# Positions of the second token half's experts moved up in the programs of a Mamba and expert block on eight cores

### What is the reference?

```python
x = L0_attn_x                                # (8, 1024, 256)
xn = layernorm(x)
# branch 1: Mamba, 512 channels, 16 states, then a feed-forward block
xs, z = split(xn @ in_proj.T)
xs = silu(causal_conv4(xs) + conv_b)
dt_r, Bm, Cm = split(xs @ x_proj.T)          # 16, 16, 16
dt = softplus(dt_r @ dt_proj.T + dt_b)
h_t = exp(dt * A) * h_(t-1) + dt * Bm * xs   # 1,024 steps, 512 channels x 16 states
y = (sum over states of h * Cm + D * xs) * silu(z)
h = ln(y @ out_proj.T + xn)
a = ln(leaky(h @ ffn_w1.T + b1) @ ffn_w2.T + b2 + h)
# branch 2: 8 experts of 128, the best 2 of them weighted per token
gates = softmax(top2(cos(xn, centroids) + xn @ w_route.T))
hid = gelu(xn @ w1[e] + b1[e])               # first layer
f = sum over e of gates[e] * (hid @ w2[e] + b2[e])  # second layer
return x + a + f
```

### Which lines change?

Only the table of positions is changed; every instruction, tile and wait stays, and so do the loops. In scan steps, for the second token half: routing goes from 103.7 to 84.3, the first layer from 103.6-117.3 to 89.3-107.0, its gelu on ScalarE from 124.5 to 116.5; the second layer (step 184 on) stays about where it was. For the first half: the gelu goes from 56.0 to 60.0, the second layer's eight half tiles from 77 (four), 87 (two) and 92 (two) to 75.3 (four), 79.8 (one) and 81.6 (three), and the feed-forward layers of the first piece, which stood ahead of most of them, now stand behind them. The silu of the third piece goes from 76.0 to 72.0. All other positions are drawn anew, most of them by a few steps.

```diff
 SLOT = {
...
-    "pe_turn_y": ((69.6979, 71.34333), (140.22805, 142.05164, 144.1674, 151.62395)),
+    "pe_turn_y": ((70.39044, 72.00738), (141.12419, 135.62528, 146.3887, 150.95631)),
...
-    "pe_out": ((56.89292,), (141.5648, 115.01869)),
+    "pe_out": ((71.39399,), (144.64297, 144.41561)),
...
-    "pe_turn_h": ((77.2461,), (160.99693, 162.51456)),
+    "pe_turn_h": ((83.87466,), (160.76428, 159.25125)),
...
-    "pe_f1": ((77.75039, 81.00744), (161.75415, 166.27237, 171.03334, 172.4865)),
+    "pe_f1": ((87.68244, 89.13126), (162.20563, 164.74925, 169.7179, 173.62621)),
...
-    "pe_f2": ((84.58769, 69.90006), (177.36464, 152.48141, 180.36851, 162.23739)),
+    "pe_f2": ((90.22449, 87.8699), (176.26768, 155.07022, 180.10068, 134.53814)),
...
-    "pe_route": ((17.54143,), (103.69187,)),
+    "pe_route": ((-4.49041,), (84.27299,)),
...
-    "pe_m1": ((23.74829, 26.12612, 27.03352, 29.12357, 31.68666, 42.4598, 47.05678, 52.0647), (103.61316, 106.31711, 108.03205, 110.38834, 112.74196, 113.8335, 115.24158, 117.27324)),
+    "pe_m1": ((22.56333, 24.35456, 28.23464, 35.50123, 39.55356, 46.27917, 47.31191, 50.16197), (89.33758, 92.04013, 94.93135, 96.69445, 101.62731, 102.41551, 104.41494, 106.95215)),
...
-    "pe_gate": ((55.26584,), (125.99263,)),
+    "pe_gate": ((10.67993,), (113.68795,)),
...
-    "pe_m2": ((76.89773, 77.43795, 72.81929, 55.04505, 87.25417, 87.32123, 91.73946, 91.43975), (184.48942, 152.03671, 185.46818, 189.2398, 192.5179, 194.271, 195.38938, 228.96194)),
+    "pe_m2": ((75.25921, 68.43185, 53.88289, 35.14199, 79.80331, 81.59308, 62.05037, 78.68836), (180.19772, 185.65175, 179.62577, 188.25244, 192.42463, 194.21223, 196.02402, 201.59365)),
...
-    "act_silu": ((12.45,), (75.96,)),
+    "act_silu": ((10.45,), (71.96,)),
...
-    "act_soft": ((34.01,), (88.9,)),
+    "act_soft": ((34.01,), (89.9,)),
...
-    "act_m1": ((20.66823, 24.45992, 29.65143, 32.6185, 34.00571, 42.81451, 48.71726, 53.89732), (101.3454, 106.93314, 107.94275, 109.1019, 110.4674, 113.03062, 115.09366, 120.56993)),
+    "act_m1": ((22.13273, 26.91523, 31.29076, 34.004, 36.00677, 43.1428, 48.60784, 52.7363), (89.04322, 93.88113, 96.10697, 98.08205, 100.44503, 102.48186, 105.12811, 110.80236)),
...
-    "act_gelu": ((56.01,), (124.5,)),
+    "act_gelu": ((60.01,), (116.5,)),
...
-    "dve_top": ((-3.82388,), (112.75655,)),
+    "dve_top": ((2.6381,), (99.28948,)),
...
-    "dve_fin": ((87.49555, 98.42801), (192.90996, 212.93327)),
+    "dve_fin": ((76.26531, 85.17494), (192.29518, 225.97259)),
...
-    "pool_aff": ((122.09832,), (165.96953, 171.81899)),
+    "pool_aff": ((108.03471,), (204.56328, 139.30309)),
...
-    "pool_mg": ((64.13243, 53.26341, 66.2752, -42.00387, 69.48237, 29.14447, 72.84143, 45.08057), (166.68309, 163.82798, 169.27005, 177.09836, 171.62722, 178.98833, 181.5471, 182.08792)),
+    "pool_mg": ((64.77294, 33.85346, 67.25064, 69.46325, 70.75764, -10.04866, 42.42463, 42.80762), (160.23839, 132.54043, 168.50544, 149.87992, 179.09389, 166.57024, 150.37303, 182.36794)),
...
 }
```

More of the change, by code:

```diff
@@ L106 @@
-    "pool_fill": ((-48.24294, -17.45808, -42.18066, -53.82092, -5.914, -48.78795, -33.10313),),
-    "pool_rows": ((-7.67658, -5.34561),),
-    "dve_sum_up": ((4.39235, 9.49318, 13.11709, 8.90148, 14.49646, -5.88258, 17.24464, 19.25164, -6.31517, 21.26265, 25.02306, 22.37907, 35.47412, -0.41773, 39.47622, 25.34071, 38.96264, 33.24655, 26.89872, 43.8264, 15.11566, 26.43643, 51.82224, 36.57539, 57.83945, 33.58943, 59.59746, 64.24339, 39.89719, 24.28625, 33.86875, 68.5685), (70.9685, 37.896, 75.92074, 60.33121, 80.73172, 51.91905, 84.21403, 68.73944, 90.09979, 90.47255, 95.90593, 46.29038, 97.46312, 94.74014, 99.64634, 65.09407, 103.69237, 103.09544, 107.89322, 97.83728, 111.85983, 65.95915, 116.91243, 114.29998, 119.9969, 86.20377, 123.18758, 83.07644, 125.52353, 120.62828, 135.65573, 94.25436), (137.21118, 123.7999, 139.54193, 134.98066, 142.14548, 136.84987, 149.81673, 140.78155, 153.75631, 144.26511, 157.49315, 158.36324, 158.88638, 160.85805, 162.79647, 158.51145, 167.65817, 161.10552, 172.80519, 158.58664, 155.9314, 178.86221, 148.34159, 185.41015, 103.86196, 190.55943, 153.50591, 156.82468, 146.44354, 196.5465, 162.57624, 199.07536)),
+    "pe_turn_x": ((-0.94343, -6.851), (58.14694,)),
@@ new lines @@
+    "pe_in": ((2.99539, 2.26898, 7.71449, 13.66031), (66.02808, 73.34392)),
+    "pe_x": ((22.36127, -4.52879, -7.28508, 4.50721), (77.81582, 37.42613, 53.12146, 7.96285)),
+    "pe_dt": ((22.91759, 26.2938, 32.60598, 35.63495), (83.1855, 85.88827)),
+    "pe_skip": ((-19.33018, 46.44406, 49.10608, 54.23828), (91.0194, 96.10204)),
+    "pe_turn_c": ((55.44166,), (114.36871,)),
+    "pe_z": ((-8.48136, 2.78589, 3.57051, 6.93313, 9.78739, 13.16931, 66.76274, 64.70946),),
+    "pe_turn_y": ((70.39044, 72.00738), (141.12419, 135.62528, 146.3887, 150.95631)),
@@ new lines @@
+    "pe_out": ((71.39399,), (144.64297, 144.41561)),
+    "pe_turn_h": ((83.87466,), (160.76428, 159.25125)),
+    "pe_f1": ((87.68244, 89.13126), (162.20563, 164.74925, 169.7179, 173.62621)),
+    "pe_f2": ((90.22449, 87.8699), (176.26768, 155.07022, 180.10068, 134.53814)),
+    "pe_cent": ((18.10477,),),
+    "pe_route": ((-4.49041,), (84.27299,)),
+    "pe_m1": ((22.56333, 24.35456, 28.23464, 35.50123, 39.55356, 46.27917, 47.31191, 50.16197), (89.33758, 92.04013, 94.93135, 96.69445, 101.62731, 102.41551, 104.41494, 106.95215)),
@@ new lines @@
+    "pe_gate": ((10.67993,), (113.68795,)),
+    "pe_m2": ((75.25921, 68.43185, 53.88289, 35.14199, 79.80331, 81.59308, 62.05037, 78.68836), (180.19772, 185.65175, 179.62577, 188.25244, 192.42463, 194.21223, 196.02402, 201.59365)),
+    "act_turn_x": ((-1.03325, -37.46081), (61.47277,)),
+    "act_in": ((2.47181, 7.51387, 9.6295, 10.24238), (67.76445, 71.08385)),
+    "act_begin": ((-13.43631, -16.00138, -16.78786, -28.33377),),
+    "act_silu": ((10.45,), (71.96,)),
+    "act_skip": ((-6.8132, 18.84253, -4.83656, 21.55465), (72.16781, 78.89501, 56.66254, 53.27431)),
@@ new lines @@
+    "act_keep": ((-60,), (51.43276,)),
+    "act_dt": ((25.83673, 30.83386, 33.12786, 34.008), (84.40519, 86.17985)),
+    "act_soft": ((34.01,), (89.9,)),
+    "act_yin": ((40.11847, 46.02577, 51.23877, 54.25837), (93.26392, 96.86679)),
+    "act_z": ((-3.01246, -0.36666, 6.32373, 9.53048, 10.2065, -3.48734, 66.70591, 68.11131),),
+    "act_yT": ((69.02527, 28.90074), (138.21209, 142.55746, 148.99444, 139.49841)),
+    "act_norm1": ((84.18279,), (158.25746, 150.69117)),
+    "act_h": ((69.75212,), (160.642, 162.25129)),
@@ new lines @@
+    "act_f1": ((86.8335, 88.26317), (166.13945, 170.20541, 164.14788, 172.8281)),
+    "act_norm2": ((103.12942,), (223.93789, 255.56427)),
+    "act_gex": ((19.24089,), (98.51844,)),
+    "act_m1": ((22.13273, 26.91523, 31.29076, 34.004, 36.00677, 43.1428, 48.60784, 52.7363), (89.04322, 93.88113, 96.10697, 98.08205, 100.44503, 102.48186, 105.12811, 110.80236)),
+    "act_gate": ((37.4585,), (113.67231,)),
+    "act_gelu": ((60.01,), (116.5,)),
+    "dve_cent": ((17.43811, 19.8337),),
+    "dve_logit": ((18.52497,), (89.34311,)),
@@ new lines @@
+    "dve_tap": ((7.94639, -20.5952, -55.0353, 11.21134, 3.36461, 15.06029, 12.79712, 0.50472, -3.00281, 15.9389, -4.34729, 5.32918), (73.40538, 47.36702, 65.41397, 42.55609, 14.76205, 15.18431, 45.92555, 43.43027, 8.64551, 46.29621, 2.37986, 58.4753)),
+    "dve_cT": ((63.07417,), (131.17689,)),
+    "dve_res1": ((75.94232,), (151.18969, 158.91638)),
+    "dve_stat1": ((60.0235, 65.2456), (144.3082, 155.34128, 129.34623)),
+    "dve_res2": ((94.52363,), (181.45121, 185.59081)),
+    "dve_stat2": ((86.78979, 77.45065), (110.28025, 103.59473, 114.43634)),
@@ new lines @@
+    "dve_top": ((2.6381,), (99.28948,)),
+    "dve_sum": ((25.70526,), (111.57513,)),
+    "dve_fin": ((76.26531, 85.17494), (192.29518, 225.97259)),
+    "pool_pad": ((0.74888,), (39.19346,)),
+    "pool_u": ((44.35062, 26.59131), (93.90878,)),
+    "pool_yz": ((65.70919, 57.31739), (142.74394, 116.06787, 126.37747, 97.69014)),
+    "pool_rs1": ((81.10579,), (160.13699,)),
+    "pool_rs2": ((97.01842,), (209.5427,)),
+    "pool_aff": ((108.03471,), (204.56328, 139.30309)),
+    "pool_res": ((120.61707,), (202.85863, 159.15935)),
@@ new lines @@
+    "pool_inv": ((17.03686,), (44.83618,)),
+    "pool_logit": ((25.847,), (92.48193,)),
+    "pool_top": ((22.14719,), (98.96565,)),
+    "pool_mask": ((-2.83885,), (62.66495,)),
+    "pool_gate": ((12.21686,), (111.62352,)),
+    "pool_mg": ((64.77294, 33.85346, 67.25064, 69.46325, 70.75764, -10.04866, 42.42463, 42.80762), (160.23839, 132.54043, 168.50544, 149.87992, 179.09389, 166.57024, 150.37303, 182.36794)),
+    "sp_rest": ((2.30562, -4.15564, 11.09585, -4.37743, -15.9115, -30.21994, 24.79643, 43.33545),),
@@ new lines @@
+    "sp_b": ((51.5079,), (106.39234,)),
+    "sp_gate": ((65.4273,), (148.55806,)),
```

(22 more changed lines are left out.)

63 lines of the change are left out of this document (removed).

### What does the profiler show before the change?

One profiled execution on the slowest core, in us unless ns is written; L12 is line 12 of the kernel. 1 busy time (PEld: TensorE's weight loads), 2 busy tenths in 40 slices (PEclk: granted clock), 3 DMA queues, 4 the chain that ended last, 5 costly groups with the idle time before them and its releaser, 6 DMA issues.

```text
span 328.2 us, 3953 instructions; the slowest of 8 cores (320.2 to 328.2 us)
## 1 busy us (share of the span) xinstructions
PE 272.5 (83%) x1214; PEld 190.5 (58%) x1214; DVE 279.5 (85%) x435; ACT 220.5 (67%) x415; POOL 226.1 (69%) x172
## 2 busy tenths in 40 slices
PE   1899978999683979999998999965469769999994
PEld 0654435345353658877886645544357554788893
DVE  2589998599989899968998898998998999999524
ACT  3468869688979767897967777769835466542140
POOL 3236700775796999887869988988579778676101
PEclk9999997799897888888888888866568869999999
DMA  6916781032004353465366386546463245310100
GB/s 152 280 37 63 232 246 65 11 59 37 33 0 98 102 120 68 98 136 120 61 134 116 75 162 130 98 99 119 92 91 52 44 69 106 103 33 2 64 3 32
DMA packets 16646, 29.90 MB, mean 91 GB/s; under 512 B 1656, under 2 KB 9152, under 8 KB 16368
## 3 DMA queue, kind: packets, MB, share of 16 engines
q1 hardware_dynamic: 14320, 21.25, 29.4%
q0 software_dynamic: 2304, 8.39, 13.2%
HBM read 20.03 MB, written 1.21 MB: 65 GB/s over the span
## 4 chain that ended last, share of the span: by engine, by line
PE 46%; DVE 24%; issue 12%; ACT 10%; DMA 4%; POOL 3%; SPq 0%; POOLq 0%; DVEq 0%; ACTq 0%
DVE hrows L1031 13%; PE hT L698 11%; PE moe_ps L1010 8%; PE moe_ps L989 5%; DVE y L1044 5%; PE side_ps L858 4%; PE side_ps L880 3%; PE pre_ps L721 3%; DMA win_s<-in_win 2%; ACT dA L1308 2%; DMA y<-moving 2%; PE side_ps L872 2%; POOL bu L1593 2%; PE pre_ps L716 2%; PE moe_ps L979 1%
## 5 line engine op out<-in xcount | busy, mean ns | idle before, releaser
L1593 POOL TENSOR_TENSOR bu<-xs,bbc 128x1024 f32<-128x1024 f32 x62 | 151.4, 2485 | 19.4 <-DVE hrows L1031 17.8
L1031 DVE TENSOR_TENSOR_SCAN hrows<-dA,carry,bu 128x512 f32<-128x512 f32 (+1 forms) x119 | 112.9, 996 | 2.2 <-ACT dA L1308 2.1
L698 PE MATMUL hT<-small_s,hrows 128*128 128x128 f32 x512 | 88.0, 315 | 29.0 <-DVE y L1044 13.9
L1308 ACT ACTIVATE dA<-dt,small_s 128x256 f32<-128x256 f32 (+1 forms) x173 | 89.9, 543 | 32.2 <-DVE hrows L1031 31.8
L698 PEld LDWEIGHTS hT<-small_s,hrows 128*128 128x128 f32 x512 | 68.5, 160 | 60.8 <-DVE hrows L1031 20.3
L1044 DVE SCALAR_TENSOR_TENSOR y<-hT,cT,y 128x512 f32<-128x512 f32 x96 | 68.3, 738 | 15.7 <-PE hT L698 14.7
L989 PE MATMUL moe_ps<-xnT,m_s 128*128 128x512 f32 x64 | 35.7, 687 | 0.9 <-ACT hid L1564 0.6
L1031 DVE TENSOR_TENSOR_SCAN hrows<-dA,bu 128x256 f32<-128x256 f32 x54 | 33.3, 671 | 1.1 <-ACT dA L1308 1.0
L1010 PE MATMUL moe_ps<-m_s,hid 128*128 128x256 f32 x128 | 32.6, 408 | 0.0
L1010 PEld LDWEIGHTS moe_ps<-m_s,hid 128*128 128x128 f32 x128 | 26.1, 206 | 4.0
L1472 ACT ACTIVATE moving<-hT,cT 128x512 f32<-128x512 f32 x32 | 20.9, 681 | 4.9 <-PE hT L698 4.7
(11 more groups left out here) (202 smaller groups left out, 393.7 us busy)
## 6 DMA issues: line engine op xcount, KB each, us to landing
y<-moving POOLq DMA_DIRECT2D x16, 512.0 KB, 5.1
bbc<-bc_rows SPq DMA_DIRECT2D x16, 256.0 KB, 3.9
grow<-g_rows SPq DMA_DIRECT2D x16, 256.0 KB, 4.1
bbc<-bc_rows SPq DMA_DIRECT2D x30, 128.0 KB, 4.7
m_s<-in_m SPq DMA_DIRECT2D x2, 1024.0 KB, 12.0
win_s<-in_win SPq DMA_DIRECT2D x2, 512.0 KB, 9.1
f_s<-in_f SPq DMA_DIRECT2D x2, 512.0 KB, 6.8
xres<-in_x SPq DMA_DIRECT2D x1, 1024.0 KB, 14.1
```

The source lines that it names most:

```text
L698: t = pe.transpose(hT[i % NHT][:, g * P:(g + 1) * P], hrows[:, (q * G + g) % (GROUPS * G), at:at + P], ident[:, :])
L1031: dve.tensor_tensor_scan(hrows[:, s % (GROUPS * G), 0:W[k]], dA_tile(s), bu_tile(i)[:, r, :], carry[:, n, g:g + 1] if k else 0.0, ALU.mult ...
L1308: act.activation(dA_tile(s), dt[:, g, held(k)], ACT.Exp, scale=nega[:, g, n:n + 1]).then_inc(s_dA, 1)
L1593: pool.tensor_tensor(bu_tile(i), xs[:, blk, held(k)], b_row(q).unsqueeze(1).to_broadcast([P, n, W[k]]), ALU.mult).then_inc(s_bu, 1)
```

### How long did it take before?

| | before |
|---|---|
| median of 3 runs | 338.27 us (332.89 to 340.22) |
| profiled execution, its own time | 329.96 us |
| its span on the slowest core | 328.2 us |
| VectorE busy | 279.5 us (85%) |
| TensorE busy | 272.5 us (83%) |
| GpSimd busy | 226.1 us (69%) |
| ScalarE busy | 220.5 us (67%) |
| DMA, mean | 91 GB/s, 29.90 MB |
| chain that ended last | TensorE 46%, VectorE 24%, issue 12%, ScalarE 10%, DMA 4%, GpSimd 3% |

### Did it help?

The edit cost 4.1% of the run time.

The changed kernel took 345.79 us (median of 4 runs, 344.41 to 353.20), the kernel before 335.58 us (median of 4, 331.25 to 340.22). It is slower: the ratio is 1.0406 with a 95% interval of 1.0344 to 1.0467, 13.6 us of 335.6.

A forecast was written before the change was run, and what follows sets the result against it. It took a full TensorE in the middle scan piece, with VectorE waiting for transposes, as the limit. From 338.3 us it took off 2 for filled idle time and added 4 for waiting: about 340 us, range 332 to 348.

The forecast's parts named there:

- The sums of busy time stay and only idle time can move: Whole kernel: no instruction changes, only what stands behind what, so each engine's busy total stays and idle time alone changes.
- The place to look: Middle scan piece: TensorE full from 120 us, VectorE losing 7.3 us to transposes behind other matmuls; wait grows 4 us.
- Closing up the second layer: First half's second layer, 17.7 us, ahead of the feed-forward layers: may fill some of TensorE's 6.4 us idle, credited 2 us.
- Packing the experts: Middle piece: some 37 us of side work closer together, fewer scan steps between for VectorE; transpose waits grow 4 us.
- The gelu: Seam between scan pieces: the gelu leaves it, worth nothing to 1 us.
- The early experts bring nothing: Near the end: the second half's second layer, which fills TensorE there, stays where it was, so no gain there.
- The strongest way to the other side: Middle piece: backlog does not grow, most of the 7.3 us goes, about 331 us; faster by over 2% given 0.25.

### Why was the prediction wrong, though its range held the time?

The prediction was 340 us, no change to speak of (1.7 us or 0.5% more), with one chance in three for slower by over 2%. The median was 345.8 us, but the kernel before took 335.6 us over its four runs, not 338.3, and by the ratio the difference is 4.1%, 13.6 us. The direction was right, the size and the cause were not, and that the time fell into the range of 332 to 348 us was luck.

**The main cause** lies outside the experts. The change put the twelve convolution taps of the third scan piece, which had stood between scans, into one block on VectorE at step 73. The second six wait inside the block for a round trip: TensorE's projection into the bank that the first six free, ScalarE's copy and tap. In the changed kernel that is a wait of 4.14 us and 11.4 us without a new scan, and steps 64 to 80 grow from 35.6 to 45.6 us. Of these 10.0 us, 5.6 are idle time of VectorE; 2.1 are additions that moved in from behind step 80, and 1.2 are longer scans. With the third piece's whole input side moved as in the change (transposes, projections, copies, taps, silu), and nothing else, the kernel before takes 45.7 us for these steps. With only a block of the twelve taps put into it, and the order of all other engines untouched, it takes 46.4 us for them and 345.27 us against 331.69 as a whole. That this 13.6 us is also the difference of the whole change is chance, as this block brings waits of its own and the change loses in other places too.

**A second cause is hidden under it.** With the first half's second layer closed up, VectorE's addition stands right behind it. In the changed kernel it waits there for 0 to 1.8 us. With the experts alone moved in the kernel before it waits 5.6 to 5.8 us on every core, and steps 64 to 80 take 40.3 us instead of 35.6. When the taps were spread again in the changed kernel, VectorE waited there too (up to 5.64 us with taps and silu put back, 6.42 us on the slowest core with everything at steps 64 to 83 put back). In the latter kernel, steps 72 to 76, where the block had stood, fell from 20.4 to 7.7 us, but steps 76 to 80 grew from 7.7 to 17.2, and in no kernel made from the changed one did steps 64 to 80 fall below 44.8 us. That the loss goes once both are undone was therefore not shown; that each of them alone makes a loss in the kernel before was.

**How much goes with the clock** is open. In the profiled executions the mean granted clock of TensorE was 0.82 to 0.84 on all cores of the changed kernel, and 0.92 and 0.86 on the two dies of the kernel before. Two cores of another run of the changed kernel had 0.90 and spanned 331.6 and 334.8 us; the four cores of the kernel before at 0.92 spanned 320.2 to 325.7. So about 10 us are lost at a nearly equal clock, and whether the order or something else brought the lower clock was not tried.

Point by point:
- "The sums of busy time stay and only idle time can move": held for the sums, VectorE 279.5 and 280.4 us.
- The place to look was said to be TensorE, full in the middle piece, and the price a growth of VectorE's 7.3 us of waiting for transposes by 4 us. This step failed. That wait fell to 4.6 us; what grew, over steps 64 to 128, were waits for decays (1.3 to 4.1 us), for the taps' input (none before, 4.1 us) and at the experts' addition (none before, 1.8 us). TensorE was less full than before, 16.36 us of work from 120 to 140 us against 19.45: the largest wait comes from what stands next to what in VectorE's order.
- Closing up the second layer was credited with 2 us from TensorE's idle time between 100 and 120 us. TensorE is busy for 14.39 us there, before 13.61 us, so 0.8 us of 6.4 was filled, and the closed-up layer, with the rest of the experts moved into the kernel before, costs VectorE a wait of 5.6 to 5.8 us.
- Packing the experts was the reason for these 4 us. Moved alone in the kernel before they cost 31 us in steps 80 to 120 (103.9 against 72.9), in the changed kernel these steps grew by 0.5 us. One price for the move fits neither; the neighbours decide.
- The gelu, moved away from the border between the second and the third scan piece, was put at a gain of nothing to 1 us: held, 0.6 us. It costs 3.4 us where it now stands and returns 4.0 us where it stood.
- "The early experts bring nothing" at the end: held, 27.5 us before and 27.7 us after from the start of the last scan.
- The step that was missing altogether: the other positions, "drawn anew, most of them by a few steps", had no term in the sum. The taps' block (in steps 64 to 80, 10.0 us) and the first piece (4.6 us in steps 0 to 64; putting it back regained 2.7 in the first 32, at a higher clock) are both there. The taps' positions are a line of the full change that the diff printed above leaves out (`dve_tap`). In effect six of them stood at steps 70.9 to 71.9 and six at 76.4 to 77.5 before, with the projection (`pe_in`) at 73.8 between them; all twelve stand at 73.4 after.
- The strongest way to the other side, that TensorE's backlog does not grow and the kernel takes 331 us, was half true: the waits for transposes did fall, by 2.7 us, but this was worth little beside the rest.

### What carries over to other kernels?

In statically woven programs, read from a diff of positions first which pieces become adjacent in one engine's order, and whether the later of two neighbours needs something that another engine can only start after the earlier one: that round trip then stalls the engine (4 to 5.5 us here), where a few other pieces between them can cover it. Give every moved group a term, also those that the description does not name. And to undo one part of a jointly moved order is a weak test: put the suspected part alone into the old kernel as well, where nothing else hides or replaces it. It shows that the part is enough, not that it is all.

### What did the runs show of the hardware that was not expected?

Some scans took far longer than their 1.26 us (512 columns) or 0.70 us (256). In the changed kernel the two beside the gelu take 7.08 us together (VectorE, then ScalarE, then GpSimd, slowest core):

```profile
228.91 7.08 DVE L1031 TENSOR_TENSOR_SCAN hrows<-own,carry,bu 128x512 f32<-128x512 f32 x2
```

```profile
226.19 1.32 ACT L1308 ACTIVATE own<-dt,small_s 128x512 f32<-128x512 f32 x2
227.54 1.28 ACT L1576 ACT_TABLE_LOAD   x1
228.83 3.71 ACT L1576 ACTIVATE hid<-hid 128x2048 f32<-128x2048 f32 x2
232.56 1.28 ACT L1577 ACT_TABLE_LOAD   x1
```

```profile
231.04 2.64 POOL L1593 TENSOR_TENSOR bu<-xs,bbc 128x1024 f32<-128x1024 f32 x1
233.54 1.35 POOL L1700 TENSOR_TENSOR h<-h,xres 128x512 f32<-128x512 f32 x1
```

These read the decay from SBUF (`own`), others from PSUM (`dA`). In four kernels (before, changed, the taps' block alone, steps 64 to 83 put back) 115 of 560 scans from `own` were stretched to over 1.3 times the normal length. 105 of the 115 began while GpSimd ran a tensor operation, and every one of the 115 ended 0.55 to 0.56 us (256 columns) or 1.08 to 1.09 us (512) after the end of such an operation, as if they had waited for GpSimd and then run through. Of the 5,584 other scans, which read the decay from PSUM, 4,195 began while GpSimd ran a tensor operation, and none of these took more than 1.08 times its length. The Trainium skill, SBUF — State Buffer, section "SBUF: two separate sides", says that a VectorE instruction with two SBUF inputs and a GpSimd instruction that reads SBUF share a port pair, which the one that starts first holds for its whole instruction while the other is blocked; the traces agree. A scan can lose two in a row: the second one above, of 4.63 us from 231.35 us, ends 1.09 us after the second of the two GpSimd operations shown. This fits the 3.4 us that the gelu's window costs in the middle piece, where its two scans have 512 columns: the scans' own time in steps 120 to 128 rose from 10.1 to 14.8 us, and fell by 2.5 us in steps 128 to 160, where the window was before.

The granted clock of TensorE was 0.94 from 20 to 40 us and 0.73 from 60 to 80 us in the changed kernel (slowest core), against 1.00 and 0.98 before. With the same first piece, in the kernel with everything at steps 64 to 83 put back, it was 1.00 and 0.90, and steps 0 to 32 took 45.4 us, 2.4 more than in the kernel before. So some 2.4 of the 4.0 us there appear even at a clock near that of before; whether the remaining 1.6 us come from the clock was not tried.
